# Embedding by one-hot and identity matmuls, roots for pairs of tiles, and one free list of work in a transformer layer

**Trace summary.** The page is one execution under the profiler, slowest core; times in us unless marked ns, Lnnn a source line. Parts: engine busy times, 40 slices in busy tenths (PEclk is TensorE's granted clock), DMA queues, the critical chain, the costliest instruction groups (busy, mean ns, idle before and its releaser), DMA issues.

```text
span 191.6 us, 3891 instructions; the slowest of 8 cores (189.3 to 191.6 us)
## 1 busy us (share of the span) xinstructions
PE 155.8 (81%) x1544; PEld 81.5 (43%) x1544; DVE 114.0 (59%) x346; ACT 122.1 (64%) x158; POOL 47.9 (25%) x68
## 2 busy tenths in 40 slices
PE   0093199958899997999889999999897886889782
PEld 0093155944444433342233346343343234359661
DVE  3279947896523798748020345860357099747892
ACT  3020022386966796999879864899856989971090
POOL 6788700783000000510997000030002000000200
PEclk9999657988999999999999999999999999999996
DMA  5998480000000000000000000000000000000031
GB/s 76 268 81 124 103 250 7 5 0 0 0 3 2 0 3 0 3 2 0 3 0 3 0 3 0 0 3 0 3 0 3 0 0 2 3 0 3 0 123 41
DMA packets 3601, 5.37 MB, mean 28 GB/s; under 512 B 1056, under 2 KB 2592, under 8 KB 3584
## 3 DMA queue, kind: packets, MB, share of 16 engines
q1 hardware_dynamic: 2912, 4.04, 8.0%
q0 software_dynamic: 384, 0.79, 4.5%
q10 hardware_dynamic: 288, 0.30, 0.4%
HBM read 4.34 MB, written 0.79 MB: 27 GB/s over the span
## 4 chain that ended last, share of the span: by engine, by line
PE 46%; DVE 22%; ACT 17%; POOL 5%; issue 4%; DMA 4%; ACTq 0%; DVEq 0%; POOLq 0%
PE ps_o L1004 17%; ACT probs L593 12%; PE ps_s L975 9%; PE ps_s L1045 4%; PE ps_j L1045 4%; DMA o_nat<-in_L_tok_token_table,idx 3%; ACT gelu L603 3%; PE ps_j L1055 2%; PE ps_j L1071 2%; DVE stack L784 2%; POOL o_nat L472 2%; PE ps_j L1060 2%; DVE wn L650 1%; DVE rn L653 1%; POOL w_nat L524 1%
## 5 line engine op out<-in xcount | busy, mean ns | idle before, releaser
L593 ACT ACTIVATE probs<-ps_s 128x1024 f32<-128x1024 f32 x96 | 91.1, 1036 | 17.9 <-PE ps_s L975 17.8
L1004 PE MATMUL ps_o<-probs,v_sb 128*32 128x256 f32 x768 | 57.6, 389 | 1.5 <-DVE o_sb L817 1.0
L975 PE MATMUL ps_s<-qT,kT 64*128 64x256 f16 (+1 forms) x288 | 35.9, 311 | 5.0 <-ACT probs L593 4.1
L1004 PEld LDWEIGHTS ps_o<-probs,v_sb 128*32 128x32 f32 x768 | 17.0, 108 | 22.8 <-issue 16.1
L975 PEld LDWEIGHTS ps_s<-qT,kT 64*128 64x128 f16 x288 | 10.1, 94 | 32.6 <-ACT probs L593 19.1
L535 POOL TENSOR_TENSOR h_all<-h_all,b_row 128x384 f32<-128x384 f32 (+1 forms) x3 | 3.8, 1265 | 74.0 <-DVE xq L851 74.0
L517 POOL TENSOR_TENSOR stack<-qk_n,stack 128x384 f16<-128x384 f32 x6 | 5.9, 984 | 36.9 <-DVE stack L778 35.7
L817 DVE COPY o_sb<-ps_o 128x256 f32<-128x256 f32 (+1 forms) x9 | 4.6, 512 | 13.9 <-PE ps_o L1004 13.9
L573 ACT ACTIVATE hnT<-ps_j 96x256 f32<-96x256 f32 x5 | 1.9, 376 | 16.0 <-PE ps_j L1038 16.0
L1055 PE MATMUL ps_j<-ident_h,stack 128*128 128x128 f16 x96 | 8.6, 235 | 1.9 <-ACT stack L587 1.5
L949 PE MATMUL ps_j<-ident 128*128 128x128 f32 x72 | 10.1, 294 | 0.0
(11 more groups left out here) (150 smaller groups left out, 231.3 us busy)
## 6 DMA issues: line engine op xcount, KB each, us to landing
w_nat<-in_L_ffn_w SPq DMA_DIRECT2D x2, 576.0 KB, 9.5
h_all<-in_positions SPq DMA_DIRECT2D x2, 384.0 KB, 7.6
gelu<-in_L_ffn_alpha_a SPq DMA_DIRECT2D x1, 384.0 KB, 5.6
out<-h_all SPq DMA_DIRECT2D x1, 384.0 KB, 2.5
out<-h_all SPq DMA_DIRECT2D x2, 192.0 KB, 2.2
gelu<-in_L_tok_segm_table ACTq DMA_DIRECT2D x1, 288.0 KB, 7.0
wqk_nat<-in_L_attn_qkv_weight SPq DMA_DIRECT2D x1, 288.0 KB, 7.9
wv<-in_values_weight_t SPq DMA_DIRECT2D x1, 144.0 KB, 8.3
```

The lines of the kernel that those rows point to most:

```text
L593: nc.scalar.activation(probs[:, u % PROBS, 2 * pair:2 * pair + 2], ps_s[:, 2 * pair:2 * pair + 2], ACT.Exp, scale=SCORE_SCALE).then_inc(ex ...
L975: last = mm(to, kT[rows, head // 2, m * P:(m + 1) * P], qT[rows, head // 2, first:first + width], start=True, stop=True)
L1004: last = mm(ps_o[32 * j:32 * (j + 1), columns], v_sb[:, m, (GH * group + j) * VE:(GH * group + j) * VE + 2 * D], src, start=(n == 0 and ha ...
```

**Starting point.**

- device time, median of 3: 193.91 us (193.47 to 194.89)
- profiled execution, its own time: 193.35 us
- its span, slowest core (all cores): 191.6 us (189.3 to 191.6)
- busy PE, ACT, DVE, POOL: 81%, 64%, 59%, 25%
- chain that ended last: PE, DVE, ACT: 46%, 22%, 17%

**Reference program.**

```python
def _L0_tok_ref(input_tensor, segment_label, token_table, segm_table):
    pos = _sinusoidal_pos(seq, token_table.shape[1])
    return segm_table[segment_label] + pos[None] + token_table[input_tensor]

def _L0_attn_ref(x, qkv_weight, proj_weight):   # H = 12 heads of D = 16, C = 192
    qkv = (x @ qkv_weight.T).reshape(Bx, Nx, 3, H, D).transpose(2, 0, 3, 1, 4)
    q, k, v = qkv[0], qkv[1], qkv[2]
    q = _layer_norm(q) * D ** -0.5
    k = _layer_norm(k)
    attn = softmax(einsum('bhnd,bhmd->bhnm', q, k))
    return einsum('bhnm,bhmd->bhnd', attn, v).transpose(0, 2, 1, 3).reshape(...) @ proj_weight.T

h = _L0_tok_ref(x, segments, token_table, segm_table)
h = h + _L0_attn_ref(_layernorm(h), qkv_weight, proj_weight)
h = h + _L0_ffn_ref(_layernorm(h), ...)         # quantised, 192 -> 768 -> gelu -> 192
```

**Change tried.** The segment row is chosen by a matmul: the one-hot labels of four tiles are transposed and multiplied with a block table `seg_rows`, and an identity matmul adds the positions in the same PSUM accumulation. Tiles 0 to 3 get their token rows from VectorE as it reads that PSUM; for tiles 4 to 7 another identity matmul adds them and ScalarE copies the sum out. Roots of tiles 0 to 3 are taken two tiles at a time, in eight steps instead of ten, with other constants. The second half of the positions is loaded after the weights, the value weights after the second gather. The list of work is written out freely: scores and heads no longer follow the scheme of `unit_lines`, and norms and products of tiles 4 to 7 stand in the loop. The diff, cut to its core:

```diff
-ROOT_STEPS = 3
 QN, QP = -8.0, 7.0
 GELU_CLIP = 10.0
 ROUND = 1.5 * 2.0 ** 23
-MAGIC = float(0x5F3759DF)
+MAGIC = float(0x5F111080)
+ROOT_B, ROOT_C = -2.25330439, 2.28251857
...
 START = """
-e0 e1 T0 t0 t1 T1 t2 t3 d d d d e3 P04 d d N0 A0 N1 A1 B0 N2 A2 q0 B1 N3 A3 q1 B2 q2 B3 q3
-e2 T3 r0 C0 T2 t4 t5 r1 C1 t6 t7 P44 N4 r2 C2 r3 C3
-d d d d d S04 n0 u0 z0 n1 u1 n2 u2 z2 N5 N6 N7 n3 u3 v0 w0 A4 z1 z3 k0 D0 D1 D2 D3 E0 B4 v1 w1 v2 w2 v3
+i d d p0 p1 K0 K1 T0 t0 t1 d P02 N0 T1 N1 t2 d A0 A1 B0 B1 t3 q0 A2 P22 q1 A3 B2 N2 N3 r0 q2 q3 r1 S02 n0 r2 B3 n1 v0
+u0 C0 z0 r3 u1 C1 v1 S22 w0 C2 D0 n2 z1 z2 w1 u2 C3 p2 T2 k0 n3 u3 D1 z3 v2 w2 v3 D2 E0 D3 p3 s
 """
 
 
 
 
 PLAN = """
-/ k1 k2 E1 q4 A5
-/ w3 E2 r4 A6
-/ k3 E3 B5 q5 A7
-/ r5 B6 q6 C4
-/ r6 B7 q7 C5
-/ r7 S44 C6
...
+k1 s
+E1 k2 t4 T3 t5 E2
+w3 t6 s s s h t7 P44 h h k3
+N4 s E3 h s h N5 A4 N6 s h B4 N7
+q4 h
+r4 A5 s s C4 h s A6 s
...
+W5 s s
+x042 d h s
+h x102 s x122 h s h
+s s
+x142 h h s h s a h b1 h h F6
 """
 TAIL = """
-h a F6 F7 Y0 G6 G7 Y2 H6 H7 l2 d d d d d m62 Y4 d d I6 I7 y0 y2 y4 b2 g2
-X20 X21 X22 X23 X24 X25 d d d d x202 x222 x242 Y6 y6
+Y0 G6 F7 Y2 G7 H6 H7 d d l2 d m62 Y4 I6 I7 y0 y2 d X20 X21 y4 X22 X23 b2 X24 X25 g2 x202 x222 d d d x242 Y6 y6
...
-def unit_lines(plan):
...
-FIRST_WORK, WORK, LAST_WORK = (words(plan, NUMBERS) for plan in (START, " ".join(unit_lines(PLAN)), TAIL))
+FIRST_WORK, WORK, LAST_WORK = (words(plan, NUMBERS) for plan in (START, PLAN, TAIL))
...
-            if kind == "B" and at[0] == TH:
-                found[kind, at] = 7
-            elif kind == "B" and at[0] < TH:
+            if kind == "B" and at[0] < TH:
                 found[kind, at] = 3 + at[0]
+            elif kind == "d" and ("B", (1,)) not in found:
+                found[kind, at] = 4
...
+        pos_sb = hn
...
-        seg_rows = rows_f[:, 0:KINDS * C].rearrange("p (k c) -> p k c", k=KINDS)
-        kind_rows = rows_f[:, KINDS * C:(KINDS + 2) * C].rearrange("p (t c) -> p t c", t=2)
+        seg_rows = rows_f[0:TH * KINDS, 2 * P:2 * P + TH * C].rearrange("k (t c) -> k t c", c=C)
+        hotT = rows_f[0:TH * KINDS, 0:2 * P].rearrange("k (h p) -> k h p", p=P)
...
+        def hot_psum(half):
+            return ps_j[0:TH * KINDS, half, 0:P]
+
+        def pair_psum(i):
+            return (ps_s[:, 0], ps_s[:, 2], ps_o[:], ps_o[:])[i][:, 0:2 * C]
+
...
-            sp.dma_start(h_all[:, 0:TH], pos_v[:, 0:TH]).then_inc(pos_loaded[0], 16)
+            sp.dma_start(pos_sb[:, 0:TH], pos_v[:, 0:TH]).then_inc(pos_loaded[0], 16)
             sp.dma_start(wqk_nat[:], wqkv[0:2 * C].rearrange("(r p) c -> p r c", p=KC)).then_inc(wqk_loaded, 16)
-            sp.dma_start(h_all[:, TH:TB], pos_v[:, TH:TB]).then_inc(pos_loaded[1], 16)
+
+            sp.wait_ge(wqk_loaded, 16)
+            sp.dma_start(pos_sb[:, TH:TB], pos_v[:, TH:TB]).then_inc(pos_loaded[1], 16)
+            sp.wait_ge(tok_gathered[1], 16)
...
-            def add_rows(i):
-
-                pool.wait_ge(hot_ready, 1)
-                pool.wait_ge(rows_loaded, 16)
-                pool.wait_ge(pos_loaded[i // 2], 16)
-                pair = h_all[:, 2 * i:2 * i + 2]
-                for k in range(KINDS):
-                    link(nc.gpsimd.tensor_tensor(kind_rows, seg_rows[:, k:k + 1].broadcast_to([P, 2, C]),
-                                                 hot[:, 2 * i:2 * i + 2, k:k + 1].broadcast_to([P, 2, C]), ALU.mult))
-                    link(nc.gpsimd.tensor_tensor(pair, pair, kind_rows, ALU.add))
-
...
-            def add_tokens(i):
-
-                for t in (2 * i, 2 * i + 1):
-                    pool.wait_ge(tok_gathered[t], 16)
-                pair = h_all[:, 2 * i:2 * i + 2]
-                nc.gpsimd.tensor_tensor(pair, tok_rows[:, 2 * i:2 * i + 2], pair, ALU.add).then_inc(late_embedded, 1)
...
-            act.dma_start(seg_rows, seg_table.unsqueeze(0).broadcast_to([P, KINDS, C])).then_inc(rows_loaded, 16)
+            act.wait_ge(rows_cleared, 1)
+            for t in range(TH):
+                act.dma_start(seg_rows[t * KINDS:(t + 1) * KINDS, t], seg_table).then_inc(rows_loaded, 16)
...
+            def embedded_pair(i):
+
+                act.wait_ge(late_mm, i - 1)
+                nc.scalar.activation(h_all[:, 2 * i:2 * i + 2].rearrange("p t c -> p (t c)"), pair_psum(i), ACT.Copy
+                                     ).then_inc(late_embedded, 1)
...
                 link(ts(y.bitcast(I32), v.bitcast(I32), -0.5, MAGIC, ALU.mult, ALU.add))
                 link(tt(v, v, y, ALU.mult))
-                for step in range(ROOT_STEPS):
-                    link(stt(out=w, in0=v, scalar=-0.5, in1=y, op0=ALU.mult, op1=ALU.mult))
-                    if step < ROOT_STEPS - 1:
-                        stt(out=v, in0=w, scalar=1.5, in1=v, op0=ALU.add, op1=ALU.mult)
-                    link(stt(out=y, in0=w, scalar=1.5, in1=y, op0=ALU.add, op1=ALU.mult))
+                link(tt(w, v, y, ALU.mult))
+                link(stt(out=w, in0=w, scalar=ROOT_B, in1=w, op0=ALU.add, op1=ALU.mult))
+                stt(out=v, in0=w, scalar=ROOT_C, in1=v, op0=ALU.add, op1=ALU.mult)
+                link(stt(out=y, in0=w, scalar=ROOT_C, in1=y, op0=ALU.add, op1=ALU.mult))
+                link(stt(out=w, in0=v, scalar=-0.5, in1=y, op0=ALU.mult, op1=ALU.mult))
...
+                for half in range(2):
+                    dve.wait_ge(hot_mm, half + 1)
+                    nc.vector.tensor_copy(hotT[:, half], hot_psum(half)).then_inc(hot_copied, 1)
...
+                dve.wait_ge(placed_mm, i + 1)
                 for t in (2 * i, 2 * i + 1):
                     dve.wait_ge(tok_gathered[t], 16)
-                dve.wait_ge(dve_step, rows_done[i])
-                pair = h_all[:, 2 * i:2 * i + 2]
-                tt(pair, tok_rows[:, 2 * i:2 * i + 2], pair, ALU.add).then_inc(embedded, 1)
+                pair = slice(2 * i, 2 * i + 2)
+                tt(h_all[:, pair], pair_psum(i).rearrange("p (t c) -> p t c", t=2), tok_rows[:, pair], ALU.add
+                   ).then_inc(embedded, 1)
...
+            def kinds_turned():
+
+                pe.wait_ge(hot_ready, 1)
+                for half in range(2):
+                    turn(hot_psum(half), hot[:, half * TH:(half + 1) * TH].rearrange("p t k -> p (t k)"), ident[:]
+                         ).then_inc(hot_mm, 1)
+
+            def positions_and_segments(i):
+
+                if i == 0:
+                    pe.wait_ge(rows_loaded, 16 * TH)
+                if i == 2:
+                    pe.wait_ge(centred, 1)
+                if i == 3:
+                    pe.wait_ge(late_embedded, 1)
+                pe.wait_ge(hot_copied, 1 + i // 2)
+                for t in range(2):
+                    mm(pair_psum(i)[:, t * C:(t + 1) * C], hotT[:, i // 2], seg_rows[:, (2 * i + t) % TH],
+                       start=(t == 0), stop=False)
+                pe.wait_ge(pos_loaded[i // 2], 16)
+                last = mm(pair_psum(i), ident[:], pos_sb[:, 2 * i:2 * i + 2].rearrange("p t c -> p (t c)"),
+                          start=False, stop=i < TH // 2)
+                if i < TH // 2:
+                    last.then_inc(placed_mm, 1)
+
+            def tokens(i):
+
+                for t in (2 * i, 2 * i + 1):
+                    pe.wait_ge(tok_gathered[t], 16)
+                mm(pair_psum(i), ident[:], tok_rows[:, 2 * i:2 * i + 2].rearrange("p t c -> p (t c)"),
+                   start=False, stop=True).then_inc(late_mm, 1)
+
...
-                    pe.wait_ge(job_out["B"], 1)
+                    pe.wait_ge(late_embedded, 2)
```

More of the change, by code:

```diff
@@ L95 @@
 START = """
-e0 e1 T0 t0 t1 T1 t2 t3 d d d d e3 P04 d d N0 A0 N1 A1 B0 N2 A2 q0 B1 N3 A3 q1 B2 q2 B3 q3
-e2 T3 r0 C0 T2 t4 t5 r1 C1 t6 t7 P44 N4 r2 C2 r3 C3
-d d d d d S04 n0 u0 z0 n1 u1 n2 u2 z2 N5 N6 N7 n3 u3 v0 w0 A4 z1 z3 k0 D0 D1 D2 D3 E0 B4 v1 w1 v2 w2 v3
+i d d p0 p1 K0 K1 T0 t0 t1 d P02 N0 T1 N1 t2 d A0 A1 B0 B1 t3 q0 A2 P22 q1 A3 B2 N2 N3 r0 q2 q3 r1 S02 n0 r2 B3 n1 v0
+u0 C0 z0 r3 u1 C1 v1 S22 w0 C2 D0 n2 z1 z2 w1 u2 C3 p2 T2 k0 n3 u3 D1 z3 v2 w2 v3 D2 E0 D3 p3 s
 """
 PLAN = """
-/ k1 k2 E1 q4 A5
-/ w3 E2 r4 A6
-/ k3 E3 B5 q5 A7
-/ r5 B6 q6 C4
-/ r6 B7 q7 C5
-/ r7 S44 C6
[L111 to L152, removed]
+k1 s
[4 more added lines that the diff above has]
+r4 A5 s s C4 h s A6 s
+B5 s s h h
+s q5 A7 B6 h s h h h q6 s r5 s C5
+r6 r7 B7 q7
+h h C6
+s s h S44 v4 s C7 w4 h v5 h s h s k4 w5 E4 k5 s h v6 h
+s
+w6 k6 E5 s E6 s v7 h
+w7 s k7 h s E7
+h s n4 z4
+n5 h z5 u4 s h h u5 d h c s
+s h Q0 D4 d h s
+s D5 s n6 h n7
+u6 u7 s h h z6 s
+s h h s z7 h h s
+D6 h s
+h s Q1 W0 s W1 D7
+s
+h h s h s h s h s
+W2 s h
+s h h
+s s F0 F1
+s h s F2 F3 h s s h G0 h G1 H0
+s h h
+s G2 G3 H1 H2 s s H3 h h s l0 m02
+s m22 h
+h s h s h h s h s
+I0 I1 s h s I2
+h I3 s h s s
+h h h s s h h
+h s h s W3 s
+F4 F5 s h h
+h h b0 s G4 G5 s H4 s H5 s
+l1 m42 h s s h s h h
+s
+I4 I5 X00 h x001 X01 X02 g0 h h X03 X04 h W4 x011 X05 g1 X10 X11 h X12 X13 X14 X15 x021 x031 d s h
+W5 s s
[3 more added lines that the diff above has]
```

(117 more changed lines are left out.)

**Forecast.** The prediction took the opening as a serial chain and the loop as limited by TensorE. It summed 193.9 - 6.5 (opening) + 3 (work moved into the loop) - 2 (mixing and tail) = 188.4, and expected 188.3 us, 184.5 to 191.8.

**After the run.** New time over old: 0.9385, so faster.

The kernel after the change took 181.87 us (median of 4 runs, 181.7 to 182.41), the kernel before 193.69 us on the same chip. The ratio is 0.9385, with a 95% interval of 0.9338 to 0.9433: 11.8 us faster, where 5.6 were forecast from 193.9.

The account below looks back on a forecast made before the run.

Parts of the forecast that it names:

- the first step: Opening, from the token sum to hn: hn at about 16 instead of 21.94 us, 6 us sooner.
- the second one: Opening, from first norm to first scores: two tiles rooted while others are multiplied, 1 to 2 us gained, 1 taken back.
- slower clock steps: Opening, products before the scores: with the position products, a cost of 1 us taken back from the gain.
- Roots by pairs: Opening: the new order roots two tiles while the others are multiplied, worth 1 to 2 us.
- The second failed term: Loop on TensorE: T3, tile 4's A and B jobs and late norms' waits add about 3 us; finer mixing returns about 1.
- The tail: End of the kernel: shorter late roots and fewer filler matmuls return 1 us.

**Why the prediction was too small.**

The direction was right, and so was the first step: the first norm was put at about 16 us, 6 us sooner, and VectorE began it at 15.04, 6.9 sooner. Part of that was what the prediction said, small steps of VectorE held up beside GpSimd's segment rows. Before, six steps from 16 to 22 us took 0.68 to 0.96 us each, and each ended within 0.05 us of the end of a GpSimd operation; the other steps of the roots took 0.15 to 0.17:

```profile
18.91 0.99 POOL L485 TENSOR_TENSOR h_all<-h_all,gelu 128x384 f32<-128x384 f32 x1
18.95 0.96 DVE L650 SCALAR_TENSOR_TENSOR wn<-vn,rn 128x4 f32<-128x4 f32 x1
19.95 0.16 DVE L652 SCALAR_TENSOR_TENSOR vn<-wn,vn 128x4 f32<-128x4 f32 x1
19.98 0.83 POOL L483 TENSOR_TENSOR gelu<-gelu,hot 128x384 f32<-128x384 f32 x1
20.03 0.79 DVE L653 SCALAR_TENSOR_TENSOR rn<-wn,rn 128x4 f32<-128x4 f32 x1
```

The step that takes `vn` times `rn` took 0.83 us there and takes 0.19 after, with no GpSimd TENSOR_TENSOR beside it. The six hold-ups add up to some 3.8 us, an estimate from these durations. The Trainium skill, "SBUF — State Buffer", section "SBUF: two separate sides", describes a port pair that VectorE and GpSimd share under an exclusive lock; that agrees with these durations, though no run here moved GpSimd's work alone.

The main cause of the measured gain is an opening 9.7 us shorter, about half of it on the slowest core because TensorE no longer falls to half clock there: first scores at 35.86 us instead of 45.56, out of 11.0 us of span. It has two parts. Over the eight cores, TensorE took up the first norm at 18.1 us (median) instead of 23.9, 5.8 us sooner; and from there to the first scores it took 16.9 to 17.1 us instead of 19.8 to 22.4. On the slowest cores the parts are 4.2 and 5.5 us. The first part does not come from the pairs: with the roots of four tiles at once in the new kernel TensorE still took up the first norm at 19.09 on the slowest core. Most of it comes with the new embedding and the shorter roots: with these and the old list TensorE took it up at 19.7 (median). The two were not tried apart, and neither was the order of the loads, which came with them. The second part is mostly the clock, 3.2 of 3.9 us on the median core and 4.8 of 5.5 on the slowest, as follows.

The step that failed is the second one: from the first norm to the scores the forecast gave 1 to 2 us and took 1 back, so at most 1 us, and counted "slower clock steps" as a cost of the new kernel. They were a cost of the old one, and the change ended them. Before, TensorE was idle for 7.1 us until 23.1 and then had a granted clock of 0.50 to 0.62 (1.2 GHz for most of it) from 24 to 32 us; after, the clock is 1.00 there (2.4 GHz) and eight matmuls of the queries' and keys' product take 2.82 us where four took 2.93. The row with a clock of 0.58 from 20 to 25 us stood in front of me, and I used it to price products, not to ask whether the new order would still leave the pause. With the old kernel's pause filled by matmuls whose results nobody reads, the way from the first transpose to the first scores fell from 20.8 us (median core) to 17.6: that is 3.2 us of half clock, 4.8 on the slowest core. With fewer such matmuls, which left the cores waits of different length, the cores that kept full clock took 17.6 to 18.1 us and those that lost it 19.3 to 20.6, in one and the same execution. The old kernel did not get faster by it with the pause fully filled (193.9 us, against 192.9 on the same chip), as the fillers themselves then held up its first products; with fewer it did by 1.7 us (191.8 against 193.5). The Trainium skill, "TensorE: Matmul & The Clock Gate", section "What's actually happening", says that throttling is the default state and activity releases it. The runs agree: filler matmuls alone kept the clock at 1.00.

Roots by pairs matter in part for the same reason, and the forecast gave them too little, 1 to 2 us. With roots of four tiles in the new kernel the time was 189.1 us instead of 181.9. TensorE then waited 3.77 us for the roots of queries and keys and ran at 0.50 from 32 to 40 us; with this pause filled the time was 186.6. So of 7.2 us about 2 (2.4, or 1.8 with the difference of the chips allowed for) were clock and some 5 the later arrival itself.

The second failed term is the loop: forecast 3 us longer for the work moved in and 1 returned, measured 1.8 us shorter. The work was sized nearly right, TensorE's busy time rose by 2.4 us. What was missed is the idle time, which fell from 10.9 to 6.7 us. This gain does not hang on the opening: with the roots of four tiles at once the loop started up to 7.2 us later and still took 123.6 us. Which part of the new order does it stays open: the one run that put the old scheme back placed the late tiles' norms too early, stalled and took 201.9 us.

The tail was forecast 1 us shorter with roots and fillers, and is 0.5 longer. Its roots did lose two steps, but TensorE, with fewer fillers, waits 2.38 us for `xq`, the quantised input of the feed-forward part, and its clock falls to 0.50 from 169 to 175 us, where before it was 1.00 up to 187:

```profile
169.34 0.63 PE L1089 MATMUL ps_s<-ident_b,xq 128*96 128x128 bf16 x4 [2.38 <-DVE xq L830]
...
169.00:172.00 3.00, 2.66 (x14) 2.26 (x15) 2.35 (x7) 0.98 (x3) 0.99 (x1) 0.50 0.00 0
172.00:175.00 3.00, 3.00 (x16) 2.68 (x15) 2.96 (x10) 3.00 (x8) 0.00 (x0) 0.50 0.51 197
```

The same wait stands on all eight cores, and on three of them the clock stayed at 1.00; one of these, core 0:

```profile
167.30 0.41 PE L1089 MATMUL ps_s<-ident_b,xq 128*96 128x128 bf16 x4 [2.38 <-DVE xq L830]
```

On these three the tail took 20.6 to 20.7 us, on the five others 21.1 to 21.3, and before 20.7 to 20.9 on all. So half clock accounts for the 0.5 us, and without it the tail would be about 0.1 us shorter than before, not 1. Whether fillers there would help was not tried.

The forecast also treated the parts as a sum. They aren't one: the new embedding with the old list took 196.7 us, 1.6% more than before. Late tiles' statistics then blocked VectorE's sums for the scores, so that these began at 45.7 us, no sooner than before, and the loop took 128.7 us on that core instead of 125.4. The embedding and the list gain only as far as nobody ahead in an engine's list is waiting.

**What to carry to other kernels.**

When a profile shows half clock in a stretch on the path, ask first what pause of TensorE came before it and whether the change closes that pause; the price is the difference between the same matmuls at the two clocks. Close the pause with work that is needed, brought forward by cutting a serial step into pieces; fillers help only while they end about when the data comes, and that differs from core to core (here twelve groups were too few on three cores of eight, and eighteen too many on five). In a list that each engine walks in order, an item that waits holds up all behind it, and on TensorE a wait of some 2 to 4 us was in most cases paid for again at half clock. Read all cores before you call a filler experiment inconclusive: one execution can hold both outcomes side by side.

**What the runs showed of the hardware.**

A pause did not have to be long, and its length alone did not decide. Waits of 1.73, 2.54 and 2.70 us (old kernel, twelve fillers, three cores) and of 3.16 us (new opening, old loop) were each followed by matmuls at half speed; after the last two a B product took 2.93 us instead of 1.5. The wait of 2.38 us in the tail after the change was followed by half speed on five cores and by full speed on three. In the kernel after, whose opening has no TensorE wait over 1.1 us once its products begin, no wait there was followed by it.

Small VectorE steps of 0.16 us took up to 0.96 us beside a GpSimd TENSOR_TENSOR, and ended with it.

The granted clock did not tell all at the start of the program. In the kernel after it reads 1.00 from the beginning, yet the same matmuls took nearly twice as long at first:

```profile
8.54 1.64 PE L930 MATMUL ps_s<-gelu 12*128 12x192 f32 x4 [1.93 <-DMA gelu<-in_L_tok_segm_table]
...
29.60 0.91 PE L930 MATMUL ps_o<-gelu 12*128 12x192 f32 x4
```

The 1.64 us are what these four took in the run with roots of four tiles where the granted clock read 0.50:

```profile
34.21 1.64 PE L930 MATMUL ps_o<-gelu 12*128 12x192 f32 x4
```
